# Attention with a narrow window: five value products for a query tile instead of six, taken five steps behind the scores

## The chip, the cores and the metric

One core of a Trainium2 chip runs the whole program. The metric is the device time in microseconds, the median over runs of the unchanged program. The profile is of one more execution, recorded by the hardware profiler.

## The reference

A transformer block on 1024 rows of width 256, in float32. The first half is attention with 16 heads of 128: every query sees the keys less than 32 positions away and the first 16 keys, and the first 16 queries see all keys.

```python
x = x + attn(layernorm(x), Wq, Wk, Wv, Wo)
#   mask  = abs(q_pos - kv_pos) < 32 | q_pos < 16 | kv_pos < 16
#   attn  = softmax(q @ k.T * 128**-0.5 + mask);  out = (attn @ v) @ Wo
x = x + ffn(layernorm(x), w1, b1, w2, b2)
#   w1, w2 ternary: clip(round(w / mean|w|), -1, 1);  gelu between them
```

## The kernel before

Float32 accuracy comes from pairs of float16 tensors, a rounded part ("high") and the rest ("low"). A product of two such numbers takes three matmuls, high by high, high by low and low by high (`PASSES`, line 29); low by low is left out. So all tiles have a dimension of two, index 0 high and index 1 low.

**Tiles.** The 1024 rows are eight query tiles of 128. Since the window is narrow, a query tile needs its own 128 keys and 80 more (`EXT`): the 16 global keys, the last 32 keys of the tile before and the first 32 of the tile behind. `scores` puts these 208 columns side by side. The probabilities of one tile are written to `ph` (high by ScalarE in `high`, low by VectorE in `low`), each in 256 columns of which the last 48 are unused; a DMA transpose (`turn` on SyncE's queue) brings two query tiles at a time into `pt`, keys on partitions. The values of the 80 further keys have to stand on the same partitions as their probabilities. That is `vext`: rows 0 to 15 the global values, rows 16 to 47 those of the tile before, rows 48 to 79 those of the tile behind, filled by four small DMAs per head (`globalvalues` and `besidevalues`). `attend` then sums six matmuls for each query tile, three over the tile's own keys and three over the 80 rows of `vext`.

**Order of the work.** It is written out by hand for each engine. A head is one `phase` of eight steps `s`, and two heads make a pair `p` (`a` is 0 for its first head, 1 for its second). At step `s` TensorE does `scores` for the tile two steps ahead, `attend` for the tile `LAG` = 4 steps back, and then a block of work "beside" it (`BESIDE`): mostly projections of the head after (K0, K1, Q0, Q1, V0, V1), in `a` = 0 also the scores of the global queries (G0, G1), in `a` = 1 their transposes and products (PT, OG). VectorE takes the row minimum and adds the mask (`least`), ScalarE the exponential (`exp`), VectorE the reciprocal of its sum, both the split (`high`, `low`) at even steps, and both empty the blocks beside (`blockhi`, `blocklo`). Each engine runs its list in order, so an instruction that waits holds all those behind it.

**GpSimd.** In each phase: `globalnorm` (only `a` = 1), `outputs` of four query tiles of the head before, then `nexthead` (three small `rowscales`, and the `split` of the next head's weights: two multiplications, the copy `globalkeys`, one subtraction), then `outputs` of the other four tiles. `outputs` needs ScalarE's `outcopy` of the PSUM bank, which stands at steps 0 and 4 (`LAG`). `globalkeys` puts the 16 global keys beside each key tile; TensorE needs it at step 6, where the scores of the next head begin. At the end of the attention GpSimd also prepares the output weights (`outputweights`, six times three instructions, lines 479 to 482), for which the projections `output` wait.

**SyncE's queue** issues in order: the transposes at even steps, behind the first of a phase the two DMAs of `besidevalues` and the three loads of weights, and at step 5 + `a` the two of `globalvalues`.

**Start.** Before the first phase, GpSimd runs `split(1, 1, None, None)`, the split of head 1 and within it the first `globalkeys`. Only behind that copy may TensorE do the first two `scores`; the last projection of head 0 (Q1) and phase 0 follow.

Of the kernel before, what the change touches and what calls it, by code (L numbers as in the profile page):

```python
# [21 lines left out]
ACT = mybir.ActivationFunctionType  # L22
# [8 lines left out]
P = 128  # L31
# [3 lines left out]
def build(nc, x_in, wq_in, wk_in, wv_in, wo_in, w1_in, b1_in, w2_in, b2_in, out):  # L35
# [59 lines left out]
    with ExitStack() as ctx:  # L95
# [132 lines left out]
        s_hi = sem("s_hi")  # L228
        s_lo = sem("s_lo")
# [71 lines left out]
        LAG = 4  # L301
# [6 lines left out]
        def _(sp):  # L308
# [13 lines left out]
            def globalvalues(a, n):  # L322

                sp.wait_ge(s_vlo, n + 1)
                for l in range(2):
                    sp.dma_start(vext[0:NG, a, l, :, :],
                                 v[0:NG, a, l, 0:1, :].to_broadcast([NG, ST, DH])).then_inc(s_vx[a], 16)

            def besidevalues(a, n):
# [3 lines left out]
                sp.dma_start(vext[NG + HALF:EXT, a, :, 0:ST - 1, :], v[0:HALF, a, :, 1:ST, :]).then_inc(s_vx[a], 16)  # L333

            def turn(p, a, t):

                n = unit(p, a, t)
                sp.wait_ge(s_lo, n + 4)
                sp.sem_inc(s_due[3], 1)
# [39 lines left out]
            for i in range(ST // 2):  # L379
                sp.wait_ge(s_fin, 2 * i + 2)  # L380
                sp.dma_start(out_v[:, 2 * i:2 * i + 2, :], xn[:, 2 * i:2 * i + 2, :]).then_inc(s_out, 16)
            sp.wait_ge(s_out, 16 * (ST // 2))
# [3 lines left out]
        def _(pool):  # L386
# [27 lines left out]
            def split(h, a, projected, first):  # L414
# [7 lines left out]
                pool.sem_inc(s_due[1], 1)  # L422
                w = wst[:, a, :, :, :].rearrange("p m c n -> p m (c n)")
# [5 lines left out]
                globalkeys(1 - a, first)  # L429
# [131 lines left out]
        def _(act):  # L561
# [45 lines left out]

            def outcopy(p, a, quad):
# [6 lines left out]
            def phase(p, a, beside, follows):  # L615
                names = order(beside)
                for s in range(ST):
# [12 lines left out]
                    if s % 2 == 0:  # L630
                        high(p, a, s)
                        high(p, a, s + 1)
                    if a == 0 and s == 7:
# [6 lines left out]
                    if s == 0 and not (p is 0 and a == 0):  # L640
                        outcopy(p - 1 + a, 1 - a, 0)
# [535 lines left out]
        def _(pe):  # L1177
# [43 lines left out]
            def attend(p, a, t):  # L1221
# [6 lines left out]
                i = 0  # L1228
                for own in range(2):
                    for lv, lp in PASSES:  # L1230
                        w = v[:, a, lv, t, :] if own == 0 else vext[0:EXT, a, lv, t, :]
                        m = pt[:, t, lp, c0:P] if own == 0 else pt[0:EXT, t, lp, P + c0:2 * P]
                        last = mm(dst, w, m, start=i == 0, stop=i == 5)  # L1233
                        i += 1
# [111 lines left out]
            def phase(p, a, beside, follows):  # L1346
# [3 lines left out]
                for s in range(ST):  # L1350
# [26 lines left out]
                    if s == LAG:  # L1377
                        pe.wait_ge(s_vlo, vs(p, a, 0))
                        pe.wait_ge(s_vx[a], p * 64 + 64)
# [91 lines left out]
            phase(LAST, 1, LASTB, False)  # L1471
            attend(LAST, 1, 4)
# [90 lines left out]
```

## Time and profile before

| | us |
|---|---|
| median of 3 runs (353.01 to 356.05) | 354.2 |
| the profiled execution, its own time | 354.04 |
| its span, first to last instruction | 352.3 |
| TensorE matmul busy | 329.6 (94%) |
| TensorE weight loads busy | 243.4 (69%) |
| VectorE busy | 283.9 (81%) |
| ScalarE busy | 225.8 (64%) |
| GpSimd busy | 188.6 (54%) |

The attention runs from about 28 to 282 us, the second half of the block behind it. A busy share is the time in which at least one instruction of the engine was open. Matmuls overlap: a group of three lasts 0.33 us although the next group begins 0.17 us after it. In a line of the timeline the first number is the start in us from the start of the span, the second the length of the merged group, and what stands in brackets is the idle time of the engine before it and what ended that.

### The profile page before, as it was taken

Reading aid. Unit: us, or ns where it says so; the run is one execution under the profiler, and the core shown is the slowest. Engines: PE = TensorE matmul, PEld = TensorE weight load, DVE = VectorE, ACT = ScalarE, POOL = GpSimd, SP = SyncE. Lnnn points to the kernel's source line nnn. Section 1 sums busy time; section 2 is a strip of 40 time slices with the busy share of each in tenths; the row PEclk is TensorE's granted clock in tenths of the full one; section 3 lists DMA queues with packets and bytes.
Section 4 is the critical chain, followed back from the end, with each engine's and each line's share of the span. In section 5 each row is a group of like instructions: output and inputs, shape, how many; then the busy total and the mean of one; then the engine's idle time right before and its main releaser. Section 6 shows DMA issues by size and latency. Waiting matters only on the chain. (4 is left out here: it accounts for less than half of the span.)

```text
span 352.3 us, 11607 instructions
## 1 busy us (share of the span) xinstructions
PE 329.6 (94%) x3935; PEld 243.4 (69%) x3935; DVE 283.9 (81%) x920; ACT 225.8 (64%) x605; POOL 188.6 (54%) x227
## 2 busy tenths in 40 slices
PE   7757899999999999999999999999998999999976
PEld 2334568676867857777686786758677889767645
DVE  7974978788888988989889898989897895448582
ACT  1533787787789778878878877787785205242450
POOL 4213648367485846848566683749999902200300
PEclk9996999999999999999999999999999999999999
DMA  8900836475354545536355363855537200000002
GB/s 237 264 16 0 143 82 140 93 134 127 86 132 91 134 111 124 130 69 161 89 132 127 82 160 84 205 146 143 132 80 92 59 2 0 2 2 0 33 7 83
DMA packets 95534, 34.62 MB, mean 98 GB/s; under 512 B 74896, under 2 KB 95504, under 8 KB 95504
## 3 DMA queue, kind: packets, MB, share of 16 engines
q1 hardware_dynamic: 94688, 33.84, 41.3%
q10 hardware_dynamic: 816, 0.39, 0.4%
q8 instruction: 18, 0.29, 0.4%
q14 instruction: 12, 0.10, 0.1%
HBM read 11.67 MB, written 1.05 MB: 36 GB/s over the span
## 5 line engine op out<-in xcount | busy, mean ns | idle before, releaser
L1195 PE MATMUL pj<-xT,wsp 128*128 128x512 f16 x372 | 92.2, 384 | 2.6 <-DVE xT L781 1.8
L1195 PEld LDWEIGHTS pj<-xT,wsp 128*128 128x128 f16 x372 | 33.5, 98 | 34.0 <-issue 3.6
L1202 PE MATMUL pj<-wsp,xT 128*128 128x128 f16 x744 | 46.7, 219 | 0.4 <-DVE v L812 0.3
L1233 PE MATMUL oo<-pt,v 128*128 128x128 f16 (+1 forms) x384 | 42.2, 219 | 3.9 <-DMA pt<-ph 2.2
L1202 PEld LDWEIGHTS pj<-wsp,xT 128*128 128x128 f16 x744 | 42.7, 98 | 0.7 <-DVE v L812 0.5
L1233 PE MATMUL oo<-pt,vext 80*128 80x128 f16 (+1 forms) x384 | 42.3, 218 | 0.0
L494 POOL TENSOR_TENSOR ot<-of,ot 128x496 f32 (+3 forms) x30 | 34.2, 1141 | 7.2 <-POOL ot L491 7.2
L597 ACT ACTIVATE ss<-ss,mn 128x208 f32<-128x208 f32 x64 | 25.9, 405 | 17.9 <-DVE mn L822 17.2
L491 POOL CAST ot<-of 128x496 f32 (+3 forms) x30 | 18.6, 619 | 33.0 <-ACT of L613 33.0
L822 DVE CUSTOM_DVE_ANT_0 ss<-ss,mask,sc 128x208 f32<-128x208 f32 x64 | 27.8, 435 | 8.8 <-PE ss L1218 8.4
L597 ACT ACTIVATE tp<-tp,mn 128x208 f32<-128x208 f32 x64 | 26.2, 409 | 10.4 <-DVE mn L822 9.5
L1218 PEld LDWEIGHTS tp<-k,q 128*128 128x128 f16 x384 | 25.1, 98 | 11.1 <-issue 2.8
L1218 PE MATMUL ss<-k,q 128*128 128x144 f16 (+1 forms) x384 | 28.7, 213 | 3.8 <-POOL k L411 3.8
L1218 PEld LDWEIGHTS ss<-k,q 128*128 128x128 f16 x384 | 23.2, 99 | 10.2 <-issue 6.5
L822 DVE CUSTOM_DVE_ANT_0 tp<-tp,mask,sc 128x208 f32<-128x208 f32 x64 | 27.8, 434 | 2.9 <-PE tp L1218 2.4
L605 ACT ACTIVATE ph<-tp,ri 128x208 f16<-128x208 f32 x64 | 24.2, 432 | 8.2 <-DVE ri L830 7.0
L427 POOL TENSOR_TENSOR wsc<-wst,rw 128x768 f32<-128x768 f32 x15 | 22.0, 1468 | 13.9 <-DVE invv L765 10.6
L1218 PE MATMUL tp<-k,q 128*128 128x144 f16 (+1 forms) x384 | 28.4, 211 | 0.0
L1233 PEld LDWEIGHTS oo<-pt,v 128*128 128x128 f16 x384 | 23.6, 98 | 5.0 <-DMA pt<-ph 2.6
L605 ACT ACTIVATE ph<-ss,ri 128x208 f16<-128x208 f32 x64 | 24.3, 431 | 4.3 <-DVE ri L830 3.1
L471 POOL TENSOR_TENSOR ge<-ge,gri 64x1024 f32<-64x1024 f32 x8 | 15.1, 1887 | 22.2 <-DVE gri L950 22.2
L1233 PEld LDWEIGHTS oo<-pt,vext 80*128 80x128 f16 x384 | 26.8, 98 | 0.0
(182 smaller groups left out, 763.3 us busy)
## 6 DMA issues: line engine op xcount, KB each, us to landing
vext<-v SPq DMA_DIRECT2D x32, 112.0 KB, 2.3
wo_st<-in_L_attn_Wo_dram SPq DMA_DIRECT2D x1, 2048.0 KB, 11.4
wst<-in_L_attn_Wk_dram SPq DMA_DIRECT2D x15, 128.0 KB, 2.3
wst<-in_L_attn_Wq_dram SPq DMA_DIRECT2D x15, 128.0 KB, 2.3
wst<-in_L_attn_Wv_dram SPq DMA_DIRECT2D x15, 128.0 KB, 2.4
x_sb<-_attn_hidden_states_dram SPq DMA_DIRECT2D x2, 512.0 KB, 5.3
vext<-v SPq DMA_DIRECT2D x32, 32.0 KB, 2.1
pt<-ph SPq DMA_TRANSPOSE x64, 2.8
```

The source lines that it names most:

```text
L427: nc.gpsimd.tensor_tensor(wsc[:, :, :], w, by, ALU.mult).then_inc(s_wk, 1)
L471: nc.gpsimd.tensor_tensor(ge[:, :], ge[:, :], by, ALU.mult).then_inc(s_gn, 1)
L491: nc.gpsimd.tensor_copy(o[:, 0, :], of[:, quad, lo:512]).then_inc(s_ohi, 1)
L494: nc.gpsimd.tensor_tensor(o[:, 1, :], of[:, quad, lo:512], o[:, 0, :], ALU.subtract).then_inc(s_olo, 1)
L597: nc.scalar.activation(sq[t % 4][:, 0:KEYS], sq[t % 4][:, 0:KEYS], ACT.Exp, bias=mn[:, b:b + 1], scale=-1.0, accum_out=rs[:, b:b + 1]).the ...
L605: nc.scalar.activation(ph[:, t % 4, 0, 0:KEYS], sq[t % 4][:, 0:KEYS], ACT.Copy, scale=ri[:, t % 2:t % 2 + 1]).then_inc(s_hi, 1)
L822: V.tensor_tensor_reduce(out=sq[t % 4][:, 0:KEYS], in0=sq[t % 4][:, 0:KEYS], in1=mask[:, var(t), :], scale=sc[:, a:a + 1], scalar=3e38, op ...
L1195: last = mm(bk[bank], wsp[:, a, lw, m, c, :], xT[:, c, lx, i * 512:(i + 1) * 512], start=n == 0, stop=n == len(passes) - 1)
L1202: last = mm((bk[bank] if to is None else to)[:, t * P:(t + 1) * P], xT[:, c, lx, (i * 4 + t) * P:(i * 4 + t + 1) * P], wsp[:, a, lw, MV, c ...
L1218: last = mm(sq[t % 4][:, c:c + n], q[:, a, lq, c0:c0 + P], taken(lk), start=i == 0, stop=i == 2)
L1233: last = mm(dst, w, m, start=i == 0, stop=i == 5)
```

## The change

In `attend` the three products over `vext` become two over all 128 rows. High probability by high value of the 80 further keys is put into the 48 rows that were free, 16 + 32 of them in the product that pairs `vext` low with probability high, the other 32 in the product that pairs `vext` high with probability low. For that, ScalarE writes second copies of these high probabilities into the 48 unused columns of `ph` (`beside_twice`, one instruction for two query tiles, at even steps behind `high`), and three more DMAs per head put high values into rows 80 to 127 of `vext`. The transpose waits for the new instruction as well (`s_hh`). `LAG` becomes 5; `outcopy` moves from steps 0 and 4 to 1 and 5, and one more `attend` follows behind the last phase. In the first `split`, `globalkeys` moves ahead of the two multiplications. The result leaves in five DMAs instead of four.

```diff
-        LAG = 4
+        LAG = 5
...
             def globalvalues(a, n):
                 sp.wait_ge(s_vlo, n + 1)
-                for l in range(2):
-                    sp.dma_start(vext[0:NG, a, l, :, :],
-                                 v[0:NG, a, l, 0:1, :].to_broadcast([NG, ST, DH])).then_inc(s_vx[a], 16)
+                for row, l, lv in ((0, 0, 0), (0, 1, 1), (EXT, 1, 0)):
+                    sp.dma_start(vext[row:row + NG, a, l, :, :],
+                                 v[0:NG, a, lv, 0:1, :].to_broadcast([NG, ST, DH])).then_inc(s_vx[a], 16)
             def besidevalues(a, n):
...
+                sp.dma_start(vext[P - HALF:P, a, 1, 1:ST, :], v[P - HALF:P, a, 0, 0:ST - 1, :]).then_inc(s_vx[a], 16)
+                sp.dma_start(vext[P - HALF:P, a, 0, 0:ST - 1, :], v[0:HALF, a, 0, 1:ST, :]).then_inc(s_vx[a], 16)
             def turn(p, a, t):
                 n = unit(p, a, t)
                 sp.wait_ge(s_lo, n + 4)
+                sp.sem_inc(s_due[3], 1)
+                sp.wait_ge(s_hh, p * ST + a * (ST // 2) + t // 2 + 1)
...
-            for i in range(ST // 2):
-                sp.wait_ge(s_fin, 2 * i + 2)
-                sp.dma_start(out_v[:, 2 * i:2 * i + 2, :], xn[:, 2 * i:2 * i + 2, :]).then_inc(s_out, 16)
+            for t, end in ((0, 2), (2, 4), (4, 6), (6, 7), (7, 8)):
+                sp.wait_ge(s_fin, end)
+                sp.dma_start(out_v[:, t:end, :], xn[:, t:end, :]).then_inc(s_out, 16)
...
                 pool.sem_inc(s_due[1], 1)
+                if first is None:
+                    globalkeys(0, None)
...
                 nc.gpsimd.tensor_tensor(hi, w, by, ALU.mult).then_inc(s_wk, 1)
-                globalkeys(1 - a, first)
+                if first is not None:
+                    globalkeys(1 - a, first)
...
+            def beside_twice(p, a, t):
+                act.wait_ge(s_hi, unit(p, a, t) + 3)
+                first = ph[:, t % 4:t % 4 + 2, 0, P:2 * P]
+                rows = list(first.ap)
+                twice = bass.AP(first.tensor, first.offset, rows[0:2] + [[HALF, 2], [1, P - EXT]])
+                nc.scalar.activation(ph[:, t % 4:t % 4 + 2, :, P + EXT:2 * P], twice, ACT.Copy).then_inc(s_hh, 1)
...
                         high(p, a, s)
                         high(p, a, s + 1)
+                        beside_twice(p, a, s)
...
-                    if s == 0 and not (p is 0 and a == 0):
+                    if s == LAG - 4 and not (p is 0 and a == 0):
                         outcopy(p - 1 + a, 1 - a, 0)
...
-                i = 0
-                for own in range(2):
-                    for lv, lp in PASSES:
-                        w = v[:, a, lv, t, :] if own == 0 else vext[0:EXT, a, lv, t, :]
-                        m = pt[:, t, lp, c0:P] if own == 0 else pt[0:EXT, t, lp, P + c0:2 * P]
-                        last = mm(dst, w, m, start=i == 0, stop=i == 5)
-                        i += 1
+                for i, (lv, lp) in enumerate(PASSES):
+                    mm(dst, v[:, a, lv, t, :], pt[:, t, lp, c0:P], start=i == 0, stop=False)
+                for l in range(2):
+                    last = mm(dst, vext[:, a, l, t, :], pt[:, t, 1 - l, P + c0:2 * P], start=False, stop=l == 1)
...
-                        pe.wait_ge(s_vx[a], p * 64 + 64)
+                        pe.wait_ge(s_vx[a], p * 112 + 112)
...
             phase(LAST, 1, LASTB, False)
+            attend(LAST, 1, 3)
             attend(LAST, 1, 4)
             attend(LAST, 1, 5)
```

## Rows read from the trace of the kernel before

**Rows 1.** The page: busy shares of the span, and the granted TensorE clock in 40 slices

```profile
PE 329.6 (94%) x3935; PEld 243.4 (69%) x3935; DVE 283.9 (81%) x920; ACT 225.8 (64%) x605; POOL 188.6 (54%) x227
...
PEclk9996999999999999999999999999999999999999
```

**Rows 2.** Busy us of the engines in one pair of heads, then clock, DMA

```profile
131.92:161.89 29.97, 29.97 (x411) 22.21 (x410) 26.51 (x94) 24.58 (x72) 19.71 (x24) 1.00 0.49 116
```

**Rows 3.** TensorE's timeline in one pair: an attend, and step 6 of each head

```profile
133.95 0.33 PE L1233 MATMUL oo<-pt,v 128*128 128x128 f16 x3
134.12 0.33 PE L1233 MATMUL oo<-pt,vext 80*128 80x128 f16 x3
...
135.14 0.45 PE L1218 MATMUL ss<-k,q 128*128 128x144 f16 x6
...
150.35 0.44 PE L1218 MATMUL ss<-k,q 128*128 128x144 f16 x6
```

**Rows 4.** GpSimd's timeline in the same pair

```profile
129.37 0.22 POOL L399 TENSOR_SCALAR rw<-rinv 128x2 f32<-128x2 f32 x1 [0.37 <-DVE inv L760]
133.26 0.40 POOL L411 COPY k<-k 128x256 f16<-128x256 f16 x1
...
142.36 0.60 POOL L491 CAST ot<-of 128x496 f32 x1 [0.64 <-ACT of L613]
148.30 0.40 POOL L411 COPY k<-k 128x256 f16<-128x256 f16 x1
```

**Rows 5.** ScalarE's and VectorE's timelines in the same pair

```profile
140.07 0.17 DVE L830 RECIPROCAL ri<-rs 128x2 f32<-128x2 f32 x1 [0.32 <-ACT ss L597]
141.51 0.59 ACT L613 ACTIVATE of<-oo 128x496 f32<-128x496 f32 x1
143.16 0.59 ACT L589 ACTIVATE k<-pj 128x512 f16<-128x512 f32 x1
149.07 0.21 ACT L589 ACTIVATE ot<-pj 128x32 f32 x1
151.04 0.76 ACT L605 ACTIVATE ph<-tp,ri 128x208 f16<-128x208 f32 x2
```

**Rows 6.** SyncE's queue in the same pair, and how long transposes take to land

```profile
144.42 0.60 SPq L333 DMA_DIRECT2D vext<-v  x1
146.97 7.22 SPq L343 DMA_TRANSPOSE pt<-ph  x3
...
DMA to landing us min/median/max: 2.7/2.8/5.1
```

**Rows 7.** Timeline of the start, all engines

```profile
21.51 1.46 PE L1195 MATMUL pj<-xT,wsp 128*128 128x512 f16 x6 [1.80 <-DVE xT L781]
24.98 1.47 POOL L427 TENSOR_TENSOR wsc<-wst,rw 128x768 f32<-128x768 f32 x1 [10.57 <-DVE invv L765]
27.82 0.40 POOL L411 COPY k<-k 128x256 f16<-128x256 f16 x1
28.18 1.64 POOL L431 TENSOR_TENSOR wsp<-wsc,wsp 128x768 f16<-128x768 f32 x1
28.36 1.20 PE L1218 MATMUL ss<-k,q 128*128 128x144 f16 x12 [3.85 <-POOL k L411]
32.66 1.87 PE L1195 MATMUL pj<-xT,wsp 128*128 128x512 f16 x6
44.33 0.34 PE L1233 MATMUL oo<-pt,v 128*128 128x128 f16 x3 [1.45 <-DMA pt<-ph]
```

**Rows 8.** The end of the attention: GpSimd's timeline, and a piece of the chain of waits

```profile
235.64 0.22 POOL L399 TENSOR_SCALAR rw<-rinv 128x2 f32<-128x2 f32 x1 [3.33 <-DVE inv L760]
257.22 0.61 POOL L491 CAST ot<-of 128x512 f16<-128x512 f32 x1 [0.41 <-ACT of L613]
...
279.05 0.96 POOL wo_sp L482
280.06 1.16 PE pj L1331 x9
```

More of the change, by code:

```diff
@@ L228, in build @@
         s_hi = sem("s_hi")
+        s_hh = sem("s_hh")
         s_lo = sem("s_lo")
@@ L378, in _ @@
             phase(LAST, 1, False, False)
-            for i in range(ST // 2):
-                sp.wait_ge(s_fin, 2 * i + 2)
-                sp.dma_start(out_v[:, 2 * i:2 * i + 2, :], xn[:, 2 * i:2 * i + 2, :]).then_inc(s_out, 16)
-            sp.wait_ge(s_out, 16 * (ST // 2))
+            for t, end in ((0, 2), (2, 4), (4, 6), (6, 7), (7, 8)):
+                sp.wait_ge(s_fin, end)
+                sp.dma_start(out_v[:, t:end, :], xn[:, t:end, :]).then_inc(s_out, 16)
+            sp.wait_ge(s_out, 16 * 5)
         @block.gpsimd
```

## The prediction

> **What bounds the kernel now.** I read the page first. TensorE is busy 94% of the span, VectorE 81%, and the granted clock is at its upper level everywhere but in one slice near 30 us [rows 1]. The busy times of a stretch show a settled loop: one pair of heads takes 29.97 us, in which TensorE is never without an open matmul, VectorE is busy for 26.5, ScalarE for 24.6 and GpSimd for 19.7 [rows 2]. So in the loop a matmul less should show, if nothing else is nearly as late. The timelines of the other engines tell how late they are, and the chain of waits tells who holds the end of the attention.
>
> By the Trainium skill (Perfetto Trace Analysis, Identifying the Most-Contended Engine) matmul busy time does not tell how near TensorE is to its peak, and weight-load time is taken instead: 69% here, under VectorE's 81%. By that rule alone the five passes bring nothing in the loop; by the busy rows alone they bring all of the next paragraph's saving.
>
> **Five passes.** Three matmuls of 128 columns start 0.17 us before the next three [rows 3], so one costs 0.056 us. Eight tiles in each of two heads: 16 x 0.056 = 0.89 us a pair. From the first step of phase 0 to step 2 of the fourteenth phase (where the end's chain begins, below) there are about 6.3 pairs: at most 5.6 us. Rows of `vext` that are filled instead of empty don't change a matmul's columns, so I cost the two wider products at nothing.
>
> **LAG 5, and what stands behind `outcopy`.** The copy moves a step later, and GpSimd waits for it, 0.64 us in `a` = 1 [rows 4]. In `a` = 1 ScalarE's copy began at 141.51, and the new place, behind the next `exp`, is where 143.16 stands [rows 5]: 1.65 us later. GpSimd's list then runs without a wait down to the key copy, which ended at 148.30 + 0.40 = 148.70 [rows 4]; it now ends at 150.35, and TensorE's step 6, which needs it, began at 150.35 [rows 3]. With the 0.3 us of ScalarE's delay below it is 150.65. In `a` = 0 the same move is worth about a step, 29.97 / 16 = 1.87 us, of which the 0.37 us that `rowscales` waited for VectorE is absorbed [rows 4]: the copy ends near 133.66 + 1.5 = 135.2, against step 6 at 135.14 [rows 3]. TensorE, with five passes, would like to be at step 6 some 0.3 us sooner (six attends by 0.056). So it stalls there for 0.4 us in `a` = 0 and 0.5 to 0.6 us in `a` = 1, in all 0.9 to 1.0 us, about what the five passes give. **I cost the settled loop at 0.0 us**, with 0.9 us a pair won as one end (no stall) and 0.9 lost as the other.
>
> **The second copies on ScalarE.** No row has this operation: 192 columns out, two tiles in one instruction. From below it is a 32-column copy, 0.21 us; from above, half of the 0.76 us that two `high` of 208 columns take, and the 0.1 us of overlap lost to waiting for them [rows 5]: 0.48. I take 0.4, nearer to the row of like size, so 3.2 us a pair of the 5.4 that ScalarE idles [rows 2]. At six of eight places it falls into an idle moment, or takes the room that `outcopy` left. At the border between the heads of a pair it does not: the global exponential stands behind it, and VectorE's reciprocal at 140.07 waited 0.32 us for ScalarE [rows 5]. There I count 0.3 us late, as above. If that cover is thinner, it is the second rival.
>
> **Queues.** SyncE gets two more DMAs in front of the second transpose of each phase: an issue takes 0.60 us, and the transpose at 146.97 already stood right behind the loads that the two join [rows 6]. So it starts 1.2 us later, 148.2, and lands 2.8 us on, at 151.0. ScalarE's `high` at step 6 reuses that `ph` slot and began at 151.04 [rows 5]: just in time, priced 0, at worst some tenths in each phase. The third global DMA stands at step 5 + `a`, 0.6 us in a queue with over a microsecond to spare. The wait for `s_hh` holds the transpose, but `low`, which it waits for anyway, ends later than the copy; cost 0. GpSimd's own list has nothing added.
>
> The Trainium skill (DMA: Bandwidth & Descriptors, Rules for kernel authors) says that transfers under 64 KB are mostly overhead and should be joined. All three new ones are; by it they cost as much as large ones. It would make the worst case above the likelier one.
>
> **First key copy.** TensorE stood 3.85 us for it; it began at 27.82, where 24.98 was open to it [rows 7]: 2.84 us. The scores then start near 25.5. What is late next is the weights' split: its end does not move (copy and multiplications change places; 28.18 + 1.64 = 29.8 [rows 7]), and phase 0's first projection needs it. That one stood at 32.66 behind a Q1 at half clock [rows 7]; now it starts at 29.9. The clock: an idle of 1.80 us at 21.51 left it up, the 3.85 us took it down to 1.2 GHz [rows 1, 7]. The new idles are about 1.0 and 1.4 us, so I keep 2.4 GHz, and that projection takes 1.46 us, like the one at 21.51, not 1.87. Together **3.1 us**. Bounds: 0 if the clock falls all the same and the next wait takes it over, 4 if the following steps, half paced by the clock so far, follow.
>
> **First head.** With a step more, the stall of 1.45 us on the transpose [rows 7] leaves `attend`, and step 4 has no attend (0.33 us), which returns behind the last phase under GpSimd's cover. But ScalarE's `high` waits for the same transpose, and two more DMAs stand before it. I take **0.9 us** of the 1.8, and 0.3 for single later waits of that kind.
>
> **The end of the attention.** From 235.64 to 280.0 GpSimd runs with hardly a wait, and the chain goes over it: the last output weights end at 279.05 + 0.96, TensorE's projections start at 280.06 [rows 8]. So the savings of the last 22 steps are covered, and what delays GpSimd's list is paid. At 257.22 it already waited 0.41 us for `outcopy` [rows 8]; with the copy a step (1.9 us) later its two waits for `outcopy` in the fifteenth phase become near 0.7 and 0.6 us, in place of 0.41. Net: **0.8 us lost**, between 0.4 and 2. The split of the last DMA out: 0.1 us won, at most 0.3.
>
> **Sum.** 3.1 + 0.9 + 0.3 + 0.0 - 0.8 + 0.1 = 3.6 us won. Against the profiled execution's 354.04 us that is 350.4; the median of the runs shown, 354.2, is 0.16 higher, so 350.6 us. Less than 1% either way (350.7 to 357.7) can't be told from no change; my forecast lies on that border.
>
> **The rivals.**
> *The five passes come through.* GpSimd's list moves with ScalarE's, and if `outcopy` finds a gap before the `exp`, or the scores of step 6 have slack behind them, TensorE does not stall. For it: TensorE never idles in the loop [rows 2]. Against: the two margins above are both spent. It gives up to 5.6 us more, 345.0; I give it 0.17.
> *The second copy lands on the loop (slower).* ScalarE would be busy 27.8 us of 29.9 and each head border would pass its delay to VectorE's reciprocal and on to `outcopy`, GpSimd's key copy and TensorE. It decides from 0.57 us a pair on, where it eats the 3.6 us. With a copy of 0.48 us in the way twice a pair, 0.9 to 1.0 us: 6.3 x 0.95 = 6.0 lost, 356.6 us. For it: the 0.32 us wait. Against: six of eight copies are covered. 0.20.
> *The start gives nothing.* The copy comes sooner, but the clock falls at the next short idles, and the split's end holds phase 0: 350.6 + 3.1 = 353.7 us. Against: the 1.80 us idle without a fall. 0.13.
> The likeliest case has 0.50, and its own range is 348.5 to 352.5.
>
> **How the numbers follow.** The range takes in the first rival's end and the second's: 345.0 to 356.7. Faster by over 1%: 0.27 of the likeliest case and 0.17: 0.44. Slower by over 1% (over 357.7): half of the second rival, if transposes or clock add to it: 0.11. The rest, 0.45, is within 1%.
>
> **What would show it.** Right: the first wait for L411 near 1 us, no slice with a lower clock, phase 0's first projection near 30 us; five matmuls an attend but pairs of still about 30 us, with TensorE now idle before step 6 until the key copy; ScalarE busy near 28 us a pair; GpSimd unbroken to the first late output projection. Wrong: pairs near 29.1 us with no wait on the key copy; or pairs over 30.5 us, with ScalarE the releaser of VectorE and transposes landing after `high` wants their slot.

## The result and the profile after

The changed kernel takes 362.4 us in the median of 6 runs (358.65 to 363.9) against 354.28 us for the kernel before, also 6 runs (351.85 to 356.05). The ratio is 1.0219, with a 95% interval of 1.0179 to 1.0258: it is slower, by 8.1 us. The forecast was 350.6 with a range up to 356.7. The profiled execution took 360.9 us. The ratios here and below leave out runs more than 1.5% above the fastest of their kernel; there was one in e14 (355.68 us) and one in e19 (359.83 us), and the medians given for these two contain it.

The page of the changed kernel: span, busy times, the granted clock in 40 slices, and the DMA issues of `vext` (KB each, us from issue to landing).

```profile
span 359.0 us, 11568 instructions
...
PE 326.8 (91%) x3807; PEld 237.1 (66%) x3807; DVE 286.7 (80%) x920; ACT 242.1 (67%) x669; POOL 188.4 (52%) x227
...
PEclk9998999999999999999999999999989999999999
...
vext<-v SPq DMA_DIRECT2D x32, 112.0 KB, 2.3
...
vext<-v SPq DMA_DIRECT2D x32, 56.0 KB, 2.0
vext<-v SPq DMA_DIRECT2D x48, 32.0 KB, 2.0
```

TensorE's matmul time falls from 329.6 to 326.8 us [rows 1], but its share of the span from 94% to 91%: matmuls were removed and idle time came. ScalarE goes from 225.8 to 242.1 us, the second copies, and is still well below VectorE. Two slices have a lower clock, one near 30 us as before and one near 260 us, which is new. Each new transfer of 56 KB or less lands in 2.0 us, hardly sooner than one of 112 KB in 2.3.

To see where the time went, I compare in the traces when TensorE starts `scores` number n (eight per head; n = 0 is the first two tiles together). In the table a minus is sooner than before, in us; the last column is the experiment e14, the changed kernel without its three new DMAs, which is told below.

```
scores of    before    after    e14
n = 1         32.13    -3.95   -3.40
n = 4         37.72    -1.29   -2.41
n = 16        61.45    -3.08   -4.19
n = 19        67.48    -1.13   -4.36
n = 52       130.29    +0.22   -5.45
n = 92       204.40    +1.19   -5.37
n = 106      231.36    +1.69   -5.72
n = 111      242.29    +3.46   -5.36
n = 121      261.59    +5.69   -4.57
```

So the start is won as foreseen, and then lost in four places: at n = 2 and 3, at 17 and 18, slowly in the loop, and in two jumps in the fourteenth and fifteenth head. The waits of all engines say what for (engine, line, waited for: us in total, times, longest).

```profile
ACT ph L613 <- DMA pt<-ph: 9.9, 12, 2.7
...
DVE am L759 <- DMA wst<-in_L_attn_Wv_dram: 4.6, 8, 1.4
PE ss L1235 <- POOL k L416: 4.3, 9, 1.0
...
DVE tqp L895 <- DMA xn<-in_L_ffn_w_dram: 2.3, 1, 2.3
...
DVE tqp L895 <- DMA w1st<-in_L_ffn_w_dram: 2.1, 1, 2.1
```

The first is ScalarE's `high`, which wants a slot of `ph` that a transpose has to read first. In the kernel before this wait was 1.9 us in 2 places, now 9.9 in 12:

```profile
ACT ph L605 <- DMA pt<-ph: 1.9, 2, 1.2
```

The second, VectorE's 4.6 us for the attention weights in 8 places, has no counterpart before; these loads stand in the same queue. ScalarE's timeline, first in the second head and then in a settled pair of heads:

```profile
60.08 0.76 ACT L613 ACTIVATE ph<-tp,ri 128x208 f16<-128x208 f32 x2 [2.70 <-DMA pt<-ph]
...
167.25 0.76 ACT L613 ACTIVATE ph<-tp,ri 128x208 f16<-128x208 f32 x2 [0.46 <-DMA pt<-ph]
...
182.40 0.76 ACT L613 ACTIVATE ph<-tp,ri 128x208 f16<-128x208 f32 x2 [0.34 <-DMA pt<-ph]
```

The reason stands in the issues of SyncE's queue (start, length, what it issues), here those of one phase:

```profile
174.84 0.60 SPq L333 DMA_DIRECT2D vext<-v  x1
175.49 0.60 SPq L334 DMA_DIRECT2D vext<-v  x1
176.14 0.59 SPq L335 DMA_DIRECT2D vext<-v  x1
176.78 0.60 SPq L336 DMA_DIRECT2D vext<-v  x1
177.59 0.41 SPq L313 DMA_DIRECT2D wst<-in_L_attn_Wk_dram  x1
178.11 0.40 SPq L313 DMA_DIRECT2D wst<-in_L_attn_Wq_dram  x1
178.61 0.42 SPq L313 DMA_DIRECT2D wst<-in_L_attn_Wv_dram  x1
179.43 6.07 SPq L348 DMA_TRANSPOSE pt<-ph  x3
```

Two issues of 0.60 us more than in [rows 6] stand in front of the loads and the next transpose, as the prediction had it. Counted from the phase's first transpose, the second one starts 5.95 us later, against 4.57 before. `high` then stood for 0.34 to 0.46 us, twice a pair, and a pair takes 30.31 us, against 29.97. In the second head the same wait was 2.70 us, since there the transposes took up to 5.3 us to land and not 2.8: the queue's delay came on top of a landing that was late in itself.

TensorE's waits in the settled pair, and those from the fourteenth head on:

```profile
166.05 0.43 PE L1235 MATMUL ss<-k,q 128*128 128x144 f16 x6 [0.49 <-POOL k L416]
...
181.52 0.43 PE L1235 MATMUL ss<-k,q 128*128 128x144 f16 x6 [0.32 <-POOL k L416]
...
239.93 1.47 PE L1212 MATMUL pj<-xT,wsp 128*128 128x512 f16 x6 [2.27 <-DVE k L814]
...
257.60 0.82 PE L1254 MATMUL pj<-k,q 128*32 128x512 f16 x6 [1.83 <-DVE q L829]
...
259.38 2.74 PE L1219 MATMUL pj<-wsp,xT 128*128 128x128 f16 x24 [0.29 <-DVE k L814]
...
284.95 1.81 PE L1345 MATMUL pj<-wo_sp,ot 128*128 128x256 f16 x15 [1.71 <-POOL wo_sp L490]
287.35 1.16 PE L1345 MATMUL pj<-wo_sp,ot 128*128 128x256 f16 x9 [0.59 <-POOL wo_sp L490]
```

The first two are the waits for GpSimd's key copy that the prediction put there. The waits of 2.27 and 1.83 us follow VectorE, and behind the second the block V0 runs for 2.74 us with the clock at its lower level (1.2 GHz), where a block of this shape takes 1.5. VectorE itself waited for loads of the feed-forward weights, which share SyncE's queue:

```profile
238.03 0.69 DVE L895 TENSOR_REDUCE tqp<-w1st 128x1 f32<-128x512 f32 x1 [2.10 <-DMA w1st<-in_L_ffn_w_dram]
...
255.75 0.69 DVE L895 TENSOR_REDUCE tqp<-xn 128x1 f32<-128x512 f32 x1 [2.32 <-DMA xn<-in_L_ffn_w_dram]
```

Before, these two waits were 0.55 and 0.97 us.

### The profile page after: what moved, and what is told of

It is laid out like the page before. It is cut to its first block and busy times, and to the rows that moved or that the text cites. A ratio compares the mean times of both kernels' runs of the same rounds, so it can differ in the third digit from the quotient of the medians.

```text
span 359.0 us, 11568 instructions
## 1 busy us (share of the span) xinstructions
PE 326.8 (91%) x3807; PEld 237.1 (66%) x3807; DVE 286.7 (80%) x920; ACT 242.1 (67%) x669; POOL 188.4 (52%) x227
## 5 line engine op out<-in xcount | busy, mean ns | idle before, releaser
L1219 PE MATMUL pj<-wsp,xT 128*128 128x128 f16 x744 | 47.9, 222 | 0.7 <-DVE k L814 0.6
L1219 PEld LDWEIGHTS pj<-wsp,xT 128*128 128x128 f16 x744 | 43.8, 99 | 1.1 <-DVE k L814 0.8
L1248 PE MATMUL oo<-pt,vext 128*128 128x128 f16 (+1 forms) x256 | 35.0, 218 | 0.0
L852 DVE SCALAR_TENSOR_TENSOR ph<-tp,ri,ph 128x208 f16<-128x208 f32 x64 | 24.6, 425 | 3.0 <-ACT ph L613 3.0
L1345 PE MATMUL pj<-wo_sp,ot 128*128 128x256 f16 x192 | 22.8, 273 | 2.8 <-POOL wo_sp L490 2.8
L439 POOL TENSOR_TENSOR wsp<-wsc,wsp 128x768 f16<-128x768 f32 x15 | 24.7, 1646 | 0.1
```

Of the source, the lines that this page charges most:

```text
L439: nc.gpsimd.tensor_tensor(lo, wsc[:, :, :], hi, ALU.subtract).then_inc(s_wsp, 1)
L852: V.scalar_tensor_tensor(ph[:, t % 4, 1, 0:KEYS], sq[t % 4][:, 0:KEYS], ri[:, t % 2:t % 2 + 1], ph[:, t % 4, 0, 0:KEYS], ALU.mult, ALU.sub ...
L1219: last = mm((bk[bank] if to is None else to)[:, t * P:(t + 1) * P], xT[:, c, lx, (i * 4 + t) * P:(i * 4 + t + 1) * P], wsp[:, a, lw, MV, c ...
L1248: last = mm(dst, vext[:, a, l, t, :], pt[:, t, 1 - l, P + c0:2 * P], start=False, stop=l == 1)
L1345: last = mm(wob[t], ot[:, lo, h, t * P:(t + 1) * P], wo_sp[:, lw, h, :], start=h == 0 and i == 0 and t not in (1, 3), stop=h == NH - 1 and ...
```

## The experiments

The theory after the result: the three new DMAs per head cost the time, through what stands behind them in SyncE's queue, and all other steps hold. The rivals: `LAG` 5 with the later `outcopy` (a stall on GpSimd's key copy in each head); ScalarE's second copies; the transfers themselves, by their bytes or by being in flight beside the transposes. The kernel before took 353.8 to 354.9 us beside the experiments.

### One part alone

**e1, the first key copy alone**, on the kernel before:

```diff
+                if first is None:
+                    globalkeys(0, None)
...
-                globalkeys(1 - a, first)
+                if first is not None:
+                    globalkeys(1 - a, first)
```

> The kernel before with one part of the change: the first key copy ahead of the two multiplications. Theory A (what the changed kernel's trace shows): the first scores start 2.8 us earlier, but TensorE then waits some 1.5 us for the split, the clock falls later and phase 0's first projection runs at half clock again, so only about 1.3 us are left: ratio 0.994 to 1.000. Rival B (my prediction's term): 3.1 us, ratio 0.991.

Measured: 350.92 us, ratio 0.992 (0.9892 to 0.9948), 3.2 us won, and it stays won to the end of the attention. In the measure of the table e1 is at -2.5 at n = 4, -3.9 at n = 8, and still -3.9 at n = 52 and at n = 121. The granted clock tells why the changed kernel had less of it at n = 4. In e1's timeline of TensorE the first projection of phase 0 is

```profile
30.60 1.46 PE L1198 MATMUL pj<-xT,wsp 128*128 128x512 f16 x6 [1.49 <-POOL wsp L434]
```

and in the changed kernel's, behind the same idle times,

```profile
25.53 0.71 PE L1235 MATMUL ss<-k,q 128*128 128x144 f16 x12 [1.01 <-POOL k L416]
...
28.07 0.27 PE L1317 MATMUL tp<-identf,am 128*3 128x128 f32 x1 [0.54 <-DVE am L759]
...
30.11 2.57 PE L1212 MATMUL pj<-xT,wsp 128*128 128x512 f16 x6 [1.49 <-POOL wsp L439]
```

After idles of 1.01, 0.54 and 1.49 us the same block took 1.46 us in one trace and 2.57 in the other, where the granted clock was 0.54. It was at the lower level, for all or part of the block, in the traces of the changed kernel, e5, e9, e10, e13, e15, e16 and e17, and at the upper one in e1, e4, e6, e7, e11, e12, e14, e18, e19 and e20.

**e2, `LAG` 5 alone**, on the kernel before:

```diff
-        LAG = 4
+        LAG = 5
...
-                    if s == 0 and not (p is 0 and a == 0):
+                    if s == LAG - 4 and not (p is 0 and a == 0):
...
+            attend(LAST, 1, 3)
             attend(LAST, 1, 4)
```

> The kernel before with LAG 5 alone (outcopy at steps 1 and 5, one more attend at the end), six matmuls, no second copies. Theory A: the key copy ends 1.7 us later, just where step 6 wants it, so TensorE waits for it 0 to 0.2 us per head, a pair grows from 29.97 to at most 30.3 us, and the end loses 0.8: plus 0 to 3 us, ratio 1.000 to 1.009. Rival B: the lag costs nothing by itself, and all of the 8 us come from the second copies and their DMAs: ratio 0.996 to 1.000 with no wait on the key copy.

Measured: 355.83 us, 1.0056 (1.0023 to 1.009). Pairs take 30.18 to 30.22 us, about 0.22 more than before. It wins 1.7 us between n = 4 and n = 8, and loses more than that in the loop and behind it. So the later `outcopy` costs time, but in all `LAG` 5 loses 1.7 us, a fifth of what is sought.

### Which part of the change costs

**e4, `outcopy` back at steps 0 and 4**, in the changed kernel:

```diff
-                    if s == LAG - 4 and not (p is 0 and a == 0):
+                    if s == 0 and not (p is 0 and a == 0):
...
-                    if s == LAG and not (p is 0 and a == 0):
+                    if s == 4 and not (p is 0 and a == 0):
```

> The changed kernel with outcopy back at steps 0 and 4 (LAG stays 5). Theory A: the wait for the key copy before step 6 (0.32 and 0.49 us) goes, the five passes show, and a pair falls from 30.3 to 29.1 to 29.6 us: 4 to 7 us less than the changed kernel, about 355 to 358 us. Rival B: ScalarE with its extra instruction sets the pair, which stays within 0.2 us of 30.3.

Measured: 360.07 us, 1.0145 (1.0092 to 1.0198), slower than the expected 355 to 358. No wait on the key copy is left in the loop, and pairs take 29.92 to 30.25 us, not 29.1 to 29.6, for ScalarE's waits for transposes are now 16.5 us. From its timeline:

```profile
153.62 0.76 ACT L613 ACTIVATE ph<-tp,ri 128x208 f16<-128x208 f32 x2 [0.73 <-DMA pt<-ph]
...
168.67 0.76 ACT L613 ACTIVATE ph<-tp,ri 128x208 f16<-128x208 f32 x2 [1.27 <-DMA pt<-ph]
```

The wait changed its place: the stall on the key copy had been covering for the late transposes.

**e5, six matmuls instead of five**, in the changed kernel, over all 128 rows (the sum then holds other terms, so only the time counts):

```diff
-                for l in range(2):
-                    last = mm(dst, vext[:, a, l, t, :], pt[:, t, 1 - l, P + c0:2 * P], start=False, stop=l == 1)
+                for i, (lv, lp) in enumerate(PASSES):
+                    last = mm(dst, vext[:, a, lv, t, :], pt[:, t, lp, P + c0:2 * P], start=False, stop=i == 2)
```

> The changed kernel with six matmuls in attend again (three over vext, low by high, high by low and high by high over all 128 rows, so the values differ; all the copies and DMAs of the change stay). Theory A: TensorE only fills the time in which it waited for the key copy, 0.8 us a pair, so a pair grows by at most 0.3 us and the run by 0 to 2 us over the changed kernel. Rival B: TensorE is the bound and the sixth matmul costs 0.89 us a pair, 7 us in all.

Measured: 362.24 us, 1.0212 (1.0165 to 1.0259), as slow as with five. The sixth matmul of each tile, up to 5.6 us of TensorE's time in the loop, is worth nothing here.

**e14, the changed kernel without its three new DMAs** (high by high of the 80 further keys is then left out of the sums; all else stays, the second copies too):

```diff
-                for row, l, lv in ((0, 0, 0), (0, 1, 1), (EXT, 1, 0)):
+                for row, l, lv in ((0, 0, 0), (0, 1, 1)):
...
-                sp.dma_start(vext[P - HALF:P, a, 1, 1:ST, :], v[P - HALF:P, a, 0, 0:ST - 1, :]).then_inc(s_vx[a], 16)
-                sp.dma_start(vext[P - HALF:P, a, 0, 0:ST - 1, :], v[0:HALF, a, 0, 1:ST, :]).then_inc(s_vx[a], 16)
```

> The changed kernel without its three new DMAs per head (rows 80 to 127 of vext stay zero, so the high by high product of the further keys is left out); five matmuls, LAG 5 and the second copies on ScalarE stay. Theory A: the DMAs' place in the queue made the losses between 60 and 110 us and with the second half's loads; without them 4 to 6 us come back, 356 to 358 us, and a settled pair stays at 30.3. Rival B: ScalarE's extra instruction makes them, and the time stays at 360 to 362.

Measured: 352.28 us, 0.9938 (0.9906 to 0.997). Expected were 356 to 358. This is the main result: the three DMAs cost 362.4 - 352.3 = 10.1 us, twice what was expected. The table above says where: the distance from the changed kernel to e14 is 1.1 us at n = 16 (the clock at the start), 5.7 at n = 52, 6.6 at n = 92, 7.4 at n = 106, 8.8 at n = 111, 10.3 at n = 121. Its pairs take 29.94 us, and TensorE's timeline has the stalls of the prediction:

```profile
160.03 0.43 PE L1233 MATMUL ss<-k,q 128*128 128x144 f16 x6 [0.51 <-POOL k L414]
...
175.12 0.43 PE L1233 MATMUL ss<-k,q 128*128 128x144 f16 x6 [0.22 <-POOL k L414]
```

0.51 (`a` = 0) and 0.22 us (`a` = 1) a pair, of the 0.89 that the five passes give.

**e18, e14 without the second copies** (`beside_twice` and the wait for `s_hh` out; high by high is left out in the same way):

```diff
-                        beside_twice(p, a, s)
...
-                sp.wait_ge(s_hh, p * ST + a * (ST // 2) + t // 2 + 1)
```

> The changed kernel without its three new DMAs and without the second copies on ScalarE and their wait (the high by high product of the further keys is left out); five matmuls, LAG 5, first key copy ahead. Theory A: the copies are covered except at the head borders, where 0.3 us a pair reach the key copy: 0 to 2 us faster than without the DMAs alone (352.3), a settled pair at 29.6 to 29.9. Rival B: ScalarE was a bound: over 4 us faster, a pair at 29.1.

Measured: 350.6 us, 0.9914 (0.988 to 0.9948), pairs of 29.79. The copies cost 0.15 us a pair, and 1.7 us in the difference of two medians whose intervals overlap. The second rival of the prediction, 0.95 us a pair, is a sixth of what it would have to be.

This also prices the sixth matmul at `LAG` 5: e2 has six and takes 30.18 us a pair or a little more, e18 has five and takes 29.79, so about 0.4 of the 0.89 us comes through. The later `outcopy` alone (e2 against before) takes 0.2 of it back, the second copies 0.15.

### Bytes, place or flight

**e17, the same three DMAs with one query tile each**, 8, 8 and 4 KB in place of 56, 56 and 32 (high by high is left out for the other tiles):

```diff
+                sp.dma_start(vext[EXT:EXT + NG, a, 1, 0:1, :], v[0:NG, a, 0, 0:1, :]).then_inc(s_vx[a], 16)
...
-                sp.dma_start(vext[P - HALF:P, a, 1, 1:ST, :], v[P - HALF:P, a, 0, 0:ST - 1, :]).then_inc(s_vx[a], 16)
-                sp.dma_start(vext[P - HALF:P, a, 0, 0:ST - 1, :], v[0:HALF, a, 0, 1:ST, :]).then_inc(s_vx[a], 16)
+                sp.dma_start(vext[P - HALF:P, a, 1, 1:2, :], v[P - HALF:P, a, 0, 0:1, :]).then_inc(s_vx[a], 16)
+                sp.dma_start(vext[P - HALF:P, a, 0, 0:1, :], v[0:HALF, a, 0, 1:2, :]).then_inc(s_vx[a], 16)
```

> The changed kernel with its three new DMAs per head in place, but each copying one query tile only (8, 8 and 4 KB instead of 56, 56 and 32 KB; the rest of the high by high product is left out). Theory A (place in the queue): an issue takes 0.60 us whatever it carries, so the transposes stay as late as in the changed kernel, and the time is within 2 us of 362. Rival B (bytes): the time falls to that of the kernel without the three DMAs, 352.

Measured: 361.62 us, 1.0223 (1.0169 to 1.0277), the same as with full transfers, and 30.3 us a pair. From SyncE's queue; the two small ones are L336 and L337:

```profile
146.85 0.62 SPq L334 DMA_DIRECT2D vext<-v  x1
147.52 0.61 SPq L335 DMA_DIRECT2D vext<-v  x1
148.18 0.59 SPq L336 DMA_DIRECT2D vext<-v  x1
148.81 0.59 SPq L337 DMA_DIRECT2D vext<-v  x1
...
151.47 6.07 SPq L349 DMA_TRANSPOSE pt<-ph  x3
```

An issue takes 0.59 us for 8 KB and 0.62 for 112 KB. By the Trainium skill (DMA: Bandwidth & Descriptors, Rules for kernel authors) a transfer under 64 KB is mostly overhead and should be joined with others; the trace agrees, and here the overhead that mattered was the 0.6 us of the issue.

**e19, two of the three on GpSimd's queue**, in front of its first outputs of a phase, in the changed kernel (they count on a semaphore of their own, for which TensorE waits too):

```diff
+            def besidetwice(a, n):
+                pool.wait_ge(s_vlo, n)
+                pool.sem_inc(s_due[1], 1)
+                pool.dma_start(vext[P - HALF:P, a, 1, 1:ST, :], v[P - HALF:P, a, 0, 0:ST - 1, :]).then_inc(s_vy[a], 16)
+                pool.dma_start(vext[P - HALF:P, a, 0, 0:ST - 1, :], v[0:HALF, a, 0, 1:ST, :]).then_inc(s_vy[a], 16)
...
+                besidetwice(a, vs(p, a, 0))
                 if not (p is 0 and a == 0):
                     outputs(p - 1 + a, 1 - a, 0)
```

> The changed kernel, but the two new DMAs from the neighbouring tiles are issued on GpSimd's queue, in front of its first outputs of a phase, where it waited 4.9 us (a = 0) and 2.3 us (a = 1) for ScalarE; they count on a semaphore of their own. SyncE keeps the third. If what costs the 10 us is the place of these issues in SyncE's queue, ScalarE's waits for transposes (9.9 us) fall under 2 us, pairs take 29.95 to 30.05 us and the median is 352.5 to 354.5. Rival: the transfers themselves disturb the transposes, from whatever queue: it stays at 360 to 363, pairs 30.3. Second rival: the issues on GpSimd take over 2 us each and delay its key copy, so that TensorE waits for that over 1 us a pair: 356 to 360.

**e20, the same, and the feed-forward loads spread over odd steps:**

```diff
-                    if p is LAST - 1 and a == 0:
-                        sp.dma_start(w1st[:, s, :], w1_in[s * P:(s + 1) * P, :]).then_inc(s_w12[0], 16)
...
+                    for i in {1: (0, 1, 2), 3: (3, 4, 5), 5: (6, 7)}.get(s, ()) if p is LAST - 1 else ():
+                        if a == 0:
+                            sp.dma_start(w1st[:, i, :], w1_in[i * P:(i + 1) * P, :]).then_inc(s_w12[0], 16)
...
```

> The kernel before it in this list, and the feed-forward loads issued at steps 1, 3 and 5, three, three and two at a time. If those loads still come late behind the transposes, VectorE's waits for w1st and xn (2.10 and 2.32 us in the changed kernel) go under 0.5 and the median is 1 to 2 us lower: 351 to 353. Rival: they were late only because the queue was, and are in time already: no difference to that kernel within 1 us.

Measured: e19 356.79 us, 1.0027 (0.9986 to 1.0067), with runs from 352.66 to 359.83 (mean clock 1.00 down to 0.976) and a profiled one of 353.3; e20 349.95 us, 0.9887 (0.9822 to 0.9952). The bytes and the transfers are the same as in the changed kernel, in both. Pairs take 29.94 and 29.93 us. GpSimd's timeline of e19:

```profile
149.76 0.57 POOL L403 DMA_DIRECT2D vext<-v  x1 [0.86 <-DVE v L839]
150.33 0.50 POOL L404 DMA_DIRECT2D vext<-v  x1
153.80 0.60 POOL L505 CAST ot<-of 128x496 f32 x1 [2.98 <-ACT of L639]
```

The two issues take 0.57 and 0.50 us and end 2.98 us ahead of the moment at which `outcopy` lets GpSimd go on. ScalarE waits for no transpose any more in e19. By the starts of `scores` e19 is 5.1 us ahead of the kernel before at n = 36 and 5.0 at n = 92 (e14: 5.5 and 5.4): what was lost in the early heads and in the loop has come back. With e17 this leaves no rival for that part: neither the bytes of the DMAs nor their flight costs the time, their place in SyncE's queue does.

The part in the fourteenth and fifteenth head is less clean. At n = 121 e19 is only 2.3 us ahead, e14 4.6, and VectorE's waits for the feed-forward loads are still 2.2 and 2.2 us. In the median e19 missed its expectation by 2.3 us and gives back 5.6 of the 10.1 us. With the loads spread (e20) those waits are gone, the runs lie closer (349.5 to 352.66), and the median is 1 us better than expected. But the spread is a second change, which the kernel before does not have either, and the changed kernel with the spread alone was not run; e12 and e15 below, which have it with all DMAs in SyncE's queue, take 354.56 and 357.74 us. Why e19's runs spread so widely is not settled. The Trainium skill (DMA: Bandwidth & Descriptors, Rules for kernel authors) also says that issuing from more engines does not help the bandwidth and saves issue time alone. Issue time was what was short here, so the gain of these two runs agrees with the second half; the first half they do not test.

### Moves within SyncE's queue

**e6, the feed-forward loads ahead of the transpose of their step**, in the changed kernel:

```diff
-                    if s % 2 == 0:
-                        turn(p, a, s)
                     if p is LAST - 1 and a == 0:
                         sp.dma_start(w1st[:, s, :], w1_in[s * P:(s + 1) * P, :]).then_inc(s_w12[0], 16)
...
+                    if s % 2 == 0:
+                        turn(p, a, s)
```

> The changed kernel with the sixteen loads of the second half's weights (phases 13 and 14) issued ahead of the transposes instead of behind them. Theory A: VectorE's waits for these loads (2.10 and 2.32 us in the changed kernel, 0.55 and 0.97 before) shrink, and 2 to 4 us of the changed kernel's loss come back, with nothing changed before 225 us. Rival B: the loads are late because the DMA engines are full, not because of their place in the queue; the waits stay and the time too (362).

Measured: 360.42 us, 1.0199 (1.0155 to 1.0244). VectorE still waits 2.0 us for `xn` and 1.3 for `w1st`, where it was 2.3 and 2.1, and the interval overlaps with that of the changed kernel: the order within a step is at most a small part of what makes these loads late. In e12, e15 and e20, which issue them in three bunches at odd steps, no wait for them of any size is left.

**e7, the two new DMAs behind the transpose of step 2:**

```diff
+                    if s == 2:
+                        besidetwice(a)
```

> The changed kernel with the two new DMAs of besidevalues issued behind the second transpose of the phase (step 2) instead of ahead of it. Theory A (the queue): that transpose starts 1.2 us sooner, ScalarE's wait for it at step 6 (9.9 us in all, 12 times) goes and so do the losses between 60 and 110 us: 2 to 4 us less than the changed kernel; in the settled loop the key copy still binds, a pair stays at 30.3. Rival B (the engines' bandwidth): the same bytes have to move, the wait stays, no gain.

Measured: 406.61 us, 1.1522 (1.1449 to 1.1594), by far outside the expectation. Now the first `attend` of each head has no values yet. TensorE's waits (as above; "issue" means that the trace names no releaser), and then a piece of its timeline:

```profile
PE oo L1251 <- issue: 27.4, 11, 3.9
...
PE oo L1251 <- DMA vext<-v: 15.5, 5, 4.5
```

```profile
173.77 0.46 PE L1251 MATMUL oo<-pt,v 128*128 128x112 f16 x3 [2.40 <-issue]
...
174.20 2.70 PE L1224 MATMUL pj<-wsp,xT 128*128 128x128 f16 x24
```

The idle of 2.40 us costs itself, and the block behind it runs at the lower level (2.70 us instead of 1.5). The mean clock of that execution was 0.941.

**e9**, e4, e6 and e7 together; **e10**, e9 with the weights' loads behind that transpose too:

```diff
-                    if s == 0 and loads:
+                    if s == 2 and loads:
```

> The changed kernel with outcopy at steps 0 and 4, the two new DMAs behind the second transpose, and the second half's loads ahead of the transposes. Theory A: each loss has its own cause, so with all three gone the pair falls to 29.1 to 29.5 us, the start's gain of about 3 us stays, and the run takes 345 to 350 us. Rival B: ScalarE (27.8 of 29.9 us busy) is the next bound: a pair stays near 29.9 and the run near 352.

> As the kernel with the three repairs, and the three loads of the next head's weights also behind the second transpose of the phase. Theory A: if the transpose was still held by the queue, this gives another 0 to 0.3 us a pair, 0 to 2 us in all; VectorE needs the weights at step 5, 2.3 us after the issue, and does not wait. Rival B: VectorE waits for the late weights (over 0.3 us a head), and it is slower than with three repairs.

Measured: e9 401.86 us, 1.1366 (1.1324 to 1.1408), by far outside its expectation like e7; e10 386.46 us, 1.0927 (1.0859 to 1.0995). With the loads out of the way `vext` comes sooner, but then VectorE waits 32.3 us for the weights.

**e11, the weights' loads ahead of a phase's first transpose; e12**, e11 with `outcopy` at 0 and 4 and the spread feed-forward loads of e20; **e13**, the same queue with six passes: the kernel before, the first key copy, the loads ahead and spread.

```diff
                 for s in range(ST):
+                    if s == 0 and loads:
+                        sp.wait_ge(s_wsp, p * 2 + a + 2)
+                        load(p * 2 + a + 3, 1 - a)
                     if s % 2 == 0:
                         turn(p, a, s)
```

> The changed kernel with the three loads of the next head's weights issued ahead of the phase's first transpose, where SyncE's queue is idle, instead of behind it and the four vext DMAs. Theory A (place in the queue): the second transpose starts 1.5 us sooner, ScalarE's waits for transposes (9.9 us, 12 times) fall under 3 us, VectorE's for the loads go, and 3 to 5 us of the changed kernel's loss come back: 357 to 359 us, with a settled pair still at 30.3 (key copy). Rival B (bandwidth of the DMA engines): the loads collide with the transposes wherever they stand, and the waits and the time stay.

> The changed kernel with outcopy at steps 0 and 4, the weights' loads ahead of the first transpose, and the second half's sixteen loads at steps 1, 3 and 5 of their phases. Theory A: key copy and transposes are both in time, so the five passes show: a pair of 29.2 to 29.6 us, 345 to 350 us in all. Rival B: ScalarE is the bound now, a pair stays at 29.9 to 30.0, and the run at 350 to 353.

> The kernel before with the first key copy ahead of the multiplications, the weights' loads ahead of the first transpose, and the second half's loads at steps 1, 3 and 5; six passes, LAG 4, no second copies. Theory A: TensorE holds the pair at 29.97, so beside the 2.8 us of the key copy only single waits go, 0.5 to 2 us: 349 to 351 us. Rival B: the queue also held the settled loop before; a pair falls by 0.3 us and the run comes to 347.

Measured: e11 359.8 us, 1.0154 (1.0099 to 1.0209); e12 354.56, 1.0001 (0.9973 to 1.0028); e13 352.72, 0.9961 (0.9935 to 0.9987). All three are slower than the expected 357 to 359, 345 to 350 and 349 to 351. ScalarE's waits for transposes fall from 9.9 us to 1.2 in e11, 4.3 in e12 and none in e13; the late one is now `vext`, for which TensorE waits 4.2, 6.6 and 2.5 us. Pairs take 30.4, 30.3 and 30.6 us. e12's TensorE:

```profile
192.31 0.32 PE L1247 MATMUL oo<-pt,v 128*128 128x112 f16 x3 [1.15 <-DMA vext<-v]
```

**e15, `besidevalues` (all four DMAs) ahead of the first transpose**, with `outcopy` at 0 and 4 and the spread loads; **e16, the same place with six passes**: the kernel before, the first key copy, its two DMAs ahead of the transpose, the spread loads.

```diff
+                    if s == 0:
+                        besidevalues(a, vs(p, a, 0))
                     if s % 2 == 0:
                         turn(p, a, s)
```

> The changed kernel with outcopy at steps 0 and 4, all four DMAs of besidevalues ahead of the phase's first transpose (SyncE's queue is idle there, and the values are ready), and the second half's loads at steps 1, 3 and 5. All the work of the change is done. Theory A (place): neither vext nor the second transpose is late, so the five passes show at last: a pair of 29.1 to 29.5 us and 344 to 349 us in all. Rival B (amount: the DMA engines or the issues themselves are too many): a pair stays over 29.9 us, the run over 352.

> The kernel before with the first key copy ahead, the two DMAs of besidevalues ahead of the phase's first transpose, and the second half's loads at steps 1, 3 and 5; six passes, LAG 4. Theory A: TensorE binds, the settled pair stays at 29.97, and only single waits go: 349 to 351 us, as with the key copy alone (350.9) or 1 to 2 us less. Rival B: below 348, then the queue held the kernel before as well.

Measured: e15 357.74 us, 1.0103 (1.0067 to 1.0138), and 30.7 us a pair, against an expectation of 344 to 349: four issues make the first transpose late, and ScalarE waits 12.4 us for transposes. e16 348.84 us, 0.9854 (0.9807 to 0.9901), pairs of 29.83: with two issues there is room. So in every order of SyncE's queue that was tried, the change's 1.8 us of issues a head made something late, while six passes fit. e16 and e20 both beat the kernel before and the changed one; between the two no difference is shown, their intervals overlap. Nor does e20's interval stand clear of that of e1, one moved copy (350.92 us). No run shows a gain of the whole kernel that comes from the five passes.

## Why the prediction was wrong, step by step

**Queues: this step failed.** It had the place and nearly the size (two issues of 0.60 us, the transpose 1.2 us later, 1.4 in the trace, landing when `high` wants its slot) and priced it at 0, "at worst some tenths in each phase", and the worst stayed out of the sum. Measured it is 10.1 us (changed kernel against e14), in four parts, most of which the rows 6 of one settled phase could not show. In the loop it was the worst case, 0.37 us a pair (30.31 against 29.94). In the second and third head the distance to e14 grew from 1.1 us at n = 16 to 5.0 at n = 36; there transposes landed in up to 5.3 us, and rows 6 show a longest landing of 5.1 for the kernel before, so the sign stood there. In the fourteenth and fifteenth head, queued further, stood the feed-forward loads that the prediction never named as customers of this queue: 3.7 us from n = 92 to n = 121. How much of this part is the place in the queue is not shown as it is for the others: from n = 92 to n = 121 the changed kernel loses 4.5 us, e17 2.6, e19 2.7 and e14 0.8, and 1.2 of the 4.5 are the clock, which fell behind one of the waits. The fourth part is the 1.1 us of the clock at the start (below). A margin of 0.04 us (151.0 against 151.04) was read as zero cost.

**The settled loop: right, once the queue is out of it.** 0.0 was forecast, with TensorE idle before step 6 for 0.4 us in `a` = 0 and 0.5 to 0.6 in `a` = 1; e14 has 0.51 and 0.22, so the larger stall is in the other head, and 29.94 us a pair, before 29.97. With this change around it the sixth matmul's removal does not pay, as e5 and e14 show. The rule of the Trainium skill (Perfetto Trace Analysis, Identifying the Most-Contended Engine) pointed to the same outcome; what held the loop in e14, however, was not VectorE's load but one copy on GpSimd.

**Second copies: right, nearly.** 0.4 us each was taken, 0.36 measured, 0.15 us a pair (e14 against e18) where the sum had them at nothing but ScalarE's 0.3 us delay.

**First key copy: right in size, wrong on the clock.** 3.1 was forecast, e1 measured 3.2. The first wait is 1.01 us and the next 1.49, as told. But the clock fell in the changed kernel's trace, and the projection at 30.11 took 2.57 us, not 1.46; this is 1.1 us that differs from trace to trace, and not in the sum.

**First head: about right, with the start.** 0.9 was taken beside the 3.1 of the start. Alone, e2 wins 1.7 between n = 4 and n = 8, but e1, without `LAG` 5, wins 1.4 at the same place: both remove the same stall on the first transpose. Together (e14) they are 4.25 us ahead at n = 8, where 4.0 was forecast. The 0.3 for later waits was too small: from n = 8 to n = 36 e14 wins 1.2 more.

**End of the attention: right in place, too small.** 0.8 lost was forecast, between 0.4 and 2. TensorE's waits for output weights are 1.71 and 0.59 us in the changed kernel; e14 is 5.4 us ahead at n = 92 and 3.6 at the end of the span, so 1.8 are lost.

Without the queue the sum would have come close: 350.6 forecast, 352.3 measured in e14 (its profiled execution 350.47), in part by luck, since the misses of the later waits and of the end nearly cancel. The rivals: the five passes did not come through, and the second copy did not land on the loop. The start did give its 3 us in e1; in the changed kernel's trace the clock fell at the short idles, as the third rival has it, and took 1.1 of them. The slower side was thus expected for a wrong reason, and the range ended 5.7 us short of the result.

## What to carry to other kernels

A DMA added to an in-order queue costs its issue time (0.6 us here, whatever its bytes) to what stands behind it, so list all customers of that queue over the whole kernel, the first heads and the last ones too, before pricing it at nothing; where a transfer lands within a tenth of its use, the delay is a term of the sum and not a zero. A small transfer belongs on the queue of an engine that idles at that moment (e19: the loop back from 30.31 to 29.94 us a pair; e20, with the feed-forward loads spread as well: 349.95 us with the same transfers that gave 362.4). A matmul removed from a loop whose next deadline is a copy on another engine gives little or nothing. And compare the repaired kernel with each part of the change alone: here one moved copy (e1) gave all that can be told from noise.

## What the runs showed of the hardware

In the settled loop an issue on SyncE took 0.59 to 0.62 us in the median for an on-chip transfer of 4 to 112 KB (a few 0.53, single ones up to 1.36), 0.40 to 0.44 for a load of 128 KB (up to 0.59), and about 1.25 for a transpose; on GpSimd's queue the same on-chip transfers took 0.57 and 0.50. After the same three idles (1.01, 0.54, 1.49 us) TensorE's granted clock fell to its lower level in some traces and stayed up in others; after a single idle of 2.40 us (e7) it fell in the trace shown, and e7's mean clock of 0.941 says that it did so more than once. But it stayed up behind one of 2.27 us in the changed kernel (at 239.93, above) and behind one of 2.39 in e19, where the next block took 1.47 us:

```profile
232.92 1.47 PE L1222 MATMUL pj<-xT,wsp 128*128 128x512 f16 x6 [2.39 <-DVE k L824]
```

Why like idles end in one level or the other is open.
